# Four slices of a dense sum placed later: from ahead of two transposes to behind the next step's scores

**Trace summary.** One profiled execution on the slowest core, in us unless ns is written; L12 is line 12 of the kernel. 1 busy time (PEld: TensorE's weight loads), 2 busy tenths in 40 slices (PEclk: granted clock), 3 DMA queues, 4 the chain that ended last, 5 costly groups with the idle time before them and its releaser, 6 DMA issues.

```text
span 1080.9 us, 20965 instructions
## 1 busy us (share of the span) xinstructions
PE 913.6 (85%) x6426; PEld 705.4 (65%) x6426; DVE 892.7 (83%) x4728; ACT 556.5 (51%) x1434; POOL 770.5 (71%) x787
## 2 busy tenths in 40 slices
PE   8886637799988799998779996879997789997898
PEld 5443334568775658785558784558785557876798
DVE  2785859889888978888979879978988988877886
ACT  2113344557365547445456556456645546725683
POOL 1177777777777777777777777777777777777750
PEclk9897859799999789998889998979998969999999
DMA  2033335378765369765359775349875338876596
GB/s 98 18 106 104 103 106 157 105 242 300 243 195 158 104 210 331 235 209 157 107 173 321 251 241 156 105 127 326 281 246 160 103 105 297 287 245 204 183 357 221
DMA packets 98690, 207.46 MB, mean 192 GB/s; under 512 B 19473, under 2 KB 24338, under 8 KB 98578
## 3 DMA queue, kind: packets, MB, share of 16 engines
q0 software_dynamic: 36864, 100.71, 31.1%
q1 hardware_dynamic: 61138, 105.15, 28.3%
q10 hardware_dynamic: 576, 0.26, 0.1%
HBM read 204.87 MB, written 1.18 MB: 191 GB/s over the span
## 4 chain that ended last, share of the span: by engine, by line
PE 58%; DVE 20%; ACT 8%; issue 6%; POOL 4%; DMA 2%; SPq 0%; DVEq 0%
PE X L1085 15%; PE X L1074 14%; PE ACC L1033 10%; PE A L1059 6%; DVE stage L773 4%; ACT rows L474 4%; POOL rows L425 4%; PE A L1166 4%; DVE stage L772 4%; DVE top_i L707 2%; DVE rows L678 2%; DVE top L704 2%; DMA stage<-in_down_t 2%; ACT gd L483 2%; PE B L1147 2%
## 5 line engine op out<-in xcount | busy, mean ns | idle before, releaser
L425 POOL DMA_INDIRECT rows<-in_table,idx x768 | 765.3, 997 | 269.6 <-issue 232.5
L474 ACT ACTIVATE rows<-rows,vals 128x128 f32<-128x128 f32 x768 | 234.0, 392 | 11.3 <-DVE vals L686 11.3
L1074 PE MATMUL X<-q2Td,stage 128*128 128x128 f32 x1536 | 195.1, 284 | 22.6 <-ACT stage L493 16.3
L1074 PEld LDWEIGHTS X<-q2Td,stage 128*128 128x128 f32 x1536 | 184.6, 195 | 32.7 <-issue 21.1
L1059 PE MATMUL A<-stage 64*128 64x128 f32 x1344 | 120.5, 337 | 80.8 <-issue 61.1
L678 DVE CUSTOM_DVE_ANT_0 rows<-rows,qin 128x128 f32<-128x128 f32 x768 | 166.9, 283 | 25.5 <-DMA rows<-in_table,idx 25.5
L1085 PEld LDWEIGHTS X<-stage,gd 128*128 128x128 f32 x1536 | 174.7, 192 | 4.9 <-issue 4.8
L1085 PE MATMUL X<-stage,gd 128*128 128x128 f32 x1536 | 176.8, 275 | 0.0
L1033 PE MATMUL ACC<-rows,ident 128*128 128x512 f32 x352 | 175.2, 639 | 0.0
L1059 PEld LDWEIGHTS A<-stage 64*128 64x128 f32 x1344 | 105.9, 236 | 100.0 <-issue 76.4
L483 ACT COPY gd<-A 128x512 f32<-128x512 f32 x168 | 89.5, 591 | 156.6 <-PE A L1059 152.1
(11 more groups left out here) (151 smaller groups left out, 822.3 us busy)
## 6 DMA issues: line engine op xcount, KB each, us to landing
stage<-in_down_t SPq DMA_DIRECT2D x192, 256.0 KB, 5.1
stage<-in_up_t SPq DMA_DIRECT2D x192, 256.0 KB, 4.0
rows<-in_table,idx POOLq DMA_INDIRECT x768
h<-in_txt SPq DMA_DIRECT2D x16, 64.0 KB, 4.1
gd<-in_patches SPq DMA_DIRECT2D x1, 768.0 KB
out<-res SPq DMA_DIRECT2D x10, 64.0 KB
gd<-in_wq_ffn SPq DMA_DIRECT2D x1, 512.0 KB, 6.1
gd<-in_keys SPq DMA_DIRECT2D x1, 512.0 KB, 6.7
```

What stands on the lines that cost most here:

```text
L425: nc.gpsimd.indirect_dma_start(rows[:, k, :], None, table, bass.IndirectOffsetOnAxis(ap=idx[:, j, k:k + 1], axis=0)).then_inc(s_rows[c], 16)
L474: ins = nc.scalar.activation(up, up, ACT.Copy, scale=vals[:, k:k + 1])
L1074: last = mm(X[:, s % 2, n * P:(n + 1) * P], w[:, n, :], q2Td[:], start=True, stop=True)
```

**Timings so far.**

| | before |
|---|---|
| time, median of 3 runs (lowest to highest) | 1084.3 us (1083.39 to 1084.65) |
| profiled execution, its own time / its span | 1082.63 us / 1080.9 us |
| TensorE matmul (PE) busy | 913.6 us, 85% |
| VectorE (DVE) busy | 892.7 us, 83% |
| GpSimd (POOL) busy | 770.5 us, 71% |
| ScalarE (ACT) busy | 556.5 us, 51% |
| mean granted TensorE clock | 0.908 of full speed |

**Reference program.**

```python
h = jnp.concatenate([tokens(x), txt], axis=1)
h = h + attn(layernorm(h))
q_tok = layernorm(h)                               # queries of the mixture
s, idx = jax.lax.top_k(sub_scores, K)              # 128 scores per half key, K = 8
best_s, best_pos = jax.lax.top_k(all_scores, K)    # of K*K pairs
w_down, w_up = w_down_embed[indices], w_up_embed[indices]
x = gelu(jnp.einsum('nd,nhkd->nhk', q_tok, w_down))
vals = x * jax.nn.softmax(best_s, axis=-1)
out = jnp.einsum('nhk,nhkd->nd', vals, w_up)
```

**Change tried.**

`SUM` gives place 2 three slices in the place of five, and place 7 seven in the place of nine. The list adds up to 28; slices 28 to 31 are now issued in the first gathered step, behind that step's attention scores and ahead of its first weights, or, in the last group, behind the turning of the hits.

```diff
-        SUM = [5, 4, 5, 0, 7, 0, 2, 9]
+        SUM = [5, 4, 3, 0, 7, 0, 2, 7]
+
+        SUMMED = sum(SUM)
...
                 def work(place):
+                    if j == 0 and place == 0 and i > 0:
+                        sums(i - 1, range(SUMMED, SLICES))
                     if counts[place] and place < 4:
                         pe.wait_ge(s_sq, f + 1)
...
             pe.wait_ge(s_topk, i * GROUP + 3)
+            sums(i - 1, range(SUMMED, SLICES))
             weights(i, range(4))
```

**Forecast.** The prediction took TensorE to set the pace where the change acts; four hand-overs gaining 6 to 8.4 us and some 0.3 us in the last group made about 7 us, giving 1077.5 us, 8 in 10 between 1074.0 and 1081.2.

**After the run.** About level: a run takes 0.27% less time than it did.

The changed kernel takes 1081.68 us (median of 20 runs, 1078.43 to 1086.69) against 1084.49 us for the kernel before beside it (20 runs, 1078.85 to 1089.25). The ratio is 0.9973 with a 95% interval of 0.996 to 0.9985: 2.9 us faster, between 1.6 and 4.3. The forecast was 7 us.

What follows compares the result with a forecast made beforehand.

Steps and rivals of the forecast that it cites:

- The turning of the hits comes 3.6 us earlier: Dense step, places 2 and 7: four slices fewer bring the turning forward 3.6 us, within the 5.1 us the hits wait.
- The moved slices fill TensorE's gap, and the weights start 1.5 us earlier: Behind the scores: moved slices fill TensorE's 1.49 us idle wait for one-hot rows; weights start about 1.5 us earlier.
- VectorE's copy of the sum holds nothing up: VectorE's copy of the finished sum, at 483.93 before, can go at about 481 and so delays nothing.
- Four groups at 1.5 to 2.1 us, 6 to 8.4 us: Hand-over in four groups: each gains 1.5 us, or up to 2.1 where the second weights chunk waited; 6 to 8.4 us.
- The sum: about 7 us at the end: Whole kernel: the gains of four hand-overs and the last group together make it about 7 us faster.
- term for late rows: At the hand-overs: GpSimd's gathers may hand VectorE its rows too late for some of the gain; no size given.
- The last group adds 0.3 us: Last group: VectorE reads the sum before making one-hot rows, and the sum ends no earlier; only some 0.3 us gained.
- The way in which it would come out slower: Moved slices at the lower TensorE clock: 3.6 us more in four groups, costing 8 us, 1092 us; slower 0.05.

**Why the prediction was wrong.**

The main cause: the change won 3.05 us in each of four groups, 12.2 us, but VectorE then waited for gathered rows that had not landed, and 9.0 us of it were lost there. With an eighth of the gathers left out of both kernels, that wait was gone and the same change was worth 13.7 us (1071.99 to 1058.33) in place of 2.9.

- *The turning of the hits comes 3.6 us earlier.* Right. In the third group, from the dense step's mask (VectorE's masking of the attention scores) to the turning it was 42.68 us before (436.36 to 479.04) and 39.11 after (433.99 to 473.10), 3.57 less. The hits, ready at 469.89, did not hold it up.
- *The moved slices fill TensorE's gap, and the weights start 1.5 us earlier.* Right: counted from the same mask, 45.96 us before and 44.40 after, 1.56 less.
- *VectorE's copy of the sum holds nothing up.* Nearly right: in the third group it waited 0.41 us for the sum, and the time from the dense step's mask to the mask behind it still fell from 47.77 to 44.72 us.
- *Four groups at 1.5 to 2.1 us, 6 to 8.4 us.* Too small as a gain at the hand-over. It was read from TensorE's gap, but the work behind goes on from VectorE's next mask, dots and one-hot rows, and that mask came 3.05 us earlier in all four groups, counted from the mask of the dense step. In the third group the one-hot rows ahead of it began 1.20 us behind the turning before and after, so they kept its 3.57 us, and 0.5 were lost between them and the mask, 0.41 of it in the wait for the sum. TensorE's own gain was more than its gap as well. In the second and third group the two chunks of weights took 3.7 to 3.8 us before and 2.06 after, where TensorE had no pause ahead of them any more. The stretch of the third group's weights, before and then after (columns: stretch, its length, TensorE's busy time and count, those of weight loads, VectorE, ScalarE and GpSimd, then the granted clock, the DMA share and GB/s):

```profile
482.30:486.20 3.90, 3.88 (x33) 3.41 (x34) 3.90 (x18) 2.37 (x5) 2.99 (x4) 0.56 0.37 102
```

```profile
478.40:480.40 2.00, 2.00 (x34) 1.88 (x33) 1.90 (x8) 0.80 (x2) 1.69 (x2) 1.00 0.49 137
```

  After a pause of 1.49 us the granted clock was 0.56, near the lower of its two levels (1.2 of 2.4 GHz); behind the moved slices it was 1.00. In the fourth and fifth group the clock was 1.00 before as well, and there the second chunk's own wait of 0.58 us and a wait of 0.2 us after it went away.
- *The sum: about 7 us at the end.* This is the step that failed. It added up four gains at the hand-over as if each reached the end, and its term for late rows was nothing: the prediction saw that gathers "may hand VectorE its rows too late for some of it", but put no size on it. The runs showed 9.0 us lost to these rows. The size could be estimated from the trace before: in the third group the sixteenth row of the tile was issued at 484.09 and VectorE took it at 487.09. With the 2.73 us that such a row took after the change, 0.3 us were left to win at that point. In the second, fourth and fifth group it was 1.2, 2.5 and 0.6 us (issued at 316.06, 649.83 and 815.48, landing after 2.96, 3.05 and 6.11 us as in the changed kernel, taken at 320.21, 655.37 and 822.18).

  These four do not add up either. GpSimd issues its rows one behind the other, so each is due at a time of its own, and whatever was won before, VectorE comes to use the fifth group's row at most those 0.6 us earlier, as long as that row is issued and lands when it did. In the two profiled executions it used the row 2.36 us earlier, and 1.77 of that is the row's own earlier issue (813.71 for 815.48). 1.0 us of this was there from the first gather on (47.09 for 48.09), ahead of anything that the change touches; and in an execution of the changed kernel with the fifth group's table loads held back, gathers began at 46.19 and the same row was issued at 816.22, later than before. So this part goes with the execution, and is not shown to be the change's. From this row to the end of the span it was 258.7 us before and 258.1 after. By this count the change itself gave only about 1.2 of the 3.0 us between the two profiled spans, 0.6 at this row and 0.6 behind it. The medians of 20 runs differ by 2.9 us all the same (between 1.6 and 4.3); how much slack the kernel before has in its other executions no trace shows, so how the 2.9 is made up stays open.
- *The last group adds 0.3 us.* In the profiled execution it cost 0.6. The turning came at 972.50, 7.2 us earlier, but two of the moved slices waited for their table slices, 0.48 and 0.21 us:

```profile
958.37 10.73 PE X L1087 x96
969.12 7.42 DMA stage<-in_up_t
976.59 1.17 PE X L1087 x8
```

  Sixteen slices run there without a pause between them ahead of the turning, and the load of the last moved one, 7.42 us long in the chain, landed at 976.59. The first one-hot row began at 977.99 for 980.88, 2.9 us earlier, though the group had begun 3.5 us earlier. With the fifth group's loads held back, in another execution, no moved slice waited, and the stretch from the group's mask to the first one-hot row took 41.35 us, against 41.95 in the kernel before: there 0.6 us were gained.
- *The way in which it would come out slower*, the moved slices at the lower clock, did not happen: in the third group the four took 3.57 us, 0.89 each as before.

The Trainium skill ("Perfetto Trace Analysis", DMA Instruction — SWDGE (GPSIMD)) says that the end of a transfer issued by GpSimd, as the trace has it, is the end of writing its descriptors, not of moving its data. The trace agrees: the gather of 482.40 ends at 483.34 in GpSimd's row, and VectorE could read the row at 485.13.

**What to carry to other kernels.**

When a wait on the critical path is shortened, look at each engine behind it for what it takes from a stream with a pace of its own, and measure when that data lands, not only whether somebody waits for it now: a list of waits shows nothing for a slack of 0.3 us, as for a large one. A gain repeated in every group does not add up past a stream that never pauses, and neither do the slacks of the groups: at each point where the stream is read, all that was won so far is cut down to the slack at that point. Two profiles of such a kernel also differ by where the stream stood in each, so compare the issue times of the same transfer before giving the difference to the change. To test it, thin the stream in both kernels and see whether the difference between them grows.

**What the runs showed of the hardware.**

- In each of the two profiled kernels GpSimd issued 768 gathers in 999 us without a real pause, mostly 0.95 us each with 0.30 between them. Some take longer, so the same row was issued at 813.71 us in one execution and at 816.22 in another.
- At the hand-overs a row could be used 2.73 to 3.17 us after its issue; with five loads of 256 KB started 1.07 us ahead of it, after 6.11 us.
- A pause of 1.5 us on TensorE was followed by a granted clock of 0.54 and 0.56 in two groups and of 1.00 in two others.
